# Adding x to read-back row tiles: accumulating transfers issued by GpSimd in place of GpSimd's additions

## Chip, cores and metric

The kernel runs on one core of a Trainium2 chip. The metric is the device time of one execution in microseconds (us), lower is better. Engines are called PE (TensorE), DVE (VectorE), ACT (ScalarE), POOL (GpSimd) and SP (SyncE).

## What is computed

x is (2, 1024, 2048) fp32, the context is (2, 2048, 2048) fp32. A quantised product is added to x, and then a linear layer with 3-bit weights is added to that sum:

```
x = x + fake_quant(layernorm(x)) @ fake_quant(ctx)
w = block_dequantize_3bit(weight_q3, weight_norm).reshape(2048, 2048)
x = x + einsum('bsi,oi->bso', layernorm(x), w) + bias
```

The first line's result is called x1 here. Its own "x +" is the addition that the change moves.

## The kernel before

The 2048 rows of both batches are 16 row tiles of 128 rows (NT = 16), numbered y = 0 to 15; a row tile is 128x2048 fp32, 1 MB. Output columns are cut into four slices of 512 (N = 512, NC = 4). Four PSUM banks acc0 to acc3 are used in turn (I = 4).

**First product.** Stages s = 0 to 7 take one batch and one slice of columns each, in two halves h = 2s and 2s+1 of four row tiles. ACT and DVE round the context slice of stage s+1 while PE multiplies stage s: SP loads it in quarters of 1 MB (next_ctx, numbered v, two for each half), ACT rounds a quarter (L437), DVE finishes it (take_ctx, L665) and raises u2_ready. At the head of a stage PE waits for all four quarters and sums them (L1041). DVE drains each bank (finish_x1, L685) into one of four resid tiles, and SP stores it to a scratch tensor in HBM (L228, 256 KB). finish_x1 waits until the store of the previous half from the same resid tile has landed (stored[i]). What is stored at this point is the product alone, without x.

**Read back.** x is added when whole rows are read back. For tiles 0 to 3, SP loads rows into y0_in, which lies in W (load_y0, L235), between the stores and context loads of halves 7 to 9, all on SP's one queue. POOL loads halves of x into the tile rows (load_half, L386), adds them in four pieces of 512 columns (L397), counts them in x_added, and saves the sum to the scratch tensor (save_x1, L380). DVE takes the row statistics of tile 0 in half 10, of tile 1 in half 11, and of tiles 2 and 3 in half 12 (y_partial, L689), each after the x_added of its tile.

**Second product.** Weights are unpacked by DVE and ACT, slice by slice, and PE multiplies row tiles 0 to 3 with slices 0 to 3 (output tiles 0 to 15), then row tiles 4 to 15, four output tiles each (16 to 63). Each output tile is 16 times three matmuls (L1081 to L1083). Row tiles 4 to 15 pass through two buffers, full and scratch (y_in): SP loads (L243, L325), POOL loads x in pieces of 512 columns (load_piece, L407), adds (L418) and saves (L380). DVE then takes statistics (y_stats, L689), ACT computes the normalised rows (L502), DVE takes the remainder (take_y, L719 and L721, which overwrites the buffer and so waits for x1_saved), and ACT issues the transposing transfer that fills yT (L510). SP reads the saved rows again, 256 KB at a time, as the residual of the output (load_resid2, L333), after x1_saved. DVE adds the residual and the bank (residual L947, finish_out L953). y_stats and take_y stand between the drains in DVE's order, so a late x_added also holds up the drains behind it. PE waits for a free bank: output tile n needs the drain of tile n - 4.

Where the order comes from: every engine's program is written out by hand, and each runs its own in order.

Of the kernel before, what the change touches and what calls it, by code (L numbers as in the profile page):

```python
# [4 lines left out]
P = 128  # L5
B, M, D = 2, 1024, 2048
N = 512
NC = D // N
T = D // P
RT = M // P  # L10
NT = B * RT
I = 4
# [13 lines left out]
UNITS = T // 2  # L26
# [5 lines left out]
def build(nc, x, ctx, s1, z1, s2, z2, wq, wn, bias, out):  # L32
    fp32, fp16, i32, i16, u8 = (mybir.dt.float32, mybir.dt.float16, mybir.dt.int32,
                                mybir.dt.int16, mybir.dt.uint8)
    ALU = mybir.AluOpType
    ACT = mybir.ActivationFunctionType
    AX = mybir.AxisListType
    x_rows = x.rearrange("b m n -> (b m) n")
# [4 lines left out]
    with stack:  # L43
# [3 lines left out]
        def sem(name):  # L47
            return stack.enter_context(nc.semaphore(name))
# [19 lines left out]
        y0_in = W[:, NC - 1].rearrange("p a t n -> p (a t n)").bitcast(fp32).rearrange("p (a n) -> p a n", a=I)  # L68
# [5 lines left out]
        rows = sb("rows", [P, 2, D], fp16)  # L74
# [19 lines left out]
        scratch = sb("scratch", [P, 5 * N], fp32)  # L94
# [8 lines left out]
        codes2 = rows[:, :].rearrange("p a n -> p (a n)").bitcast(i32).rearrange("p (b a n) -> p b a n", b=2, a=2)  # L103
        norms_2 = sb("norms_2", [P, NC, P], fp32)
        bias_0 = wtmp[:, 0:N]
        x_half = rows[:, :].bitcast(fp32)
        x_piece = [scratch[:, 4 * N:5 * N], norms_2[:, :].rearrange("p o n -> p (o n)")]

        spare = W[:, NC - 1].rearrange("p a t n -> p (a t n)").bitcast(fp32)
        wf3 = spare[:, 0:4 * N].rearrange("p (b a n) -> p b a n", b=2, a=2)  # L110
# [70 lines left out]
        shift_ready = sem("shift_ready")  # L181
        spread_done = sem("spread_done")
        spread_ready = sem("spread_ready")
        half_loaded = [sem(f"half_loaded{j}") for j in range(2)]
        piece_loaded = [sem(f"piece_loaded{j}") for j in range(2)]
        x_added = sem("x_added")
        x1_saved = [sem(f"x1_saved{i}") for i in range(I)]
        xstat_link = sem("xstat_link")
        x_rounded = sem("x_rounded")
# [177 lines left out]
        @block.gpsimd  # L367
        def _(pool):
            pool.memset(ones_h[:, :], 1.0).then_inc(const_set, 1)
            pool.memset(ident_h[:, :], 0.0).then_inc(ident_clear, 1)  # L370
            pool.memset(ident_f[:, :], 0.0).then_inc(ident_clear, 1)
            pool.wait_ge(ident_clear, 2)
            for m in (ident_h, ident_f):
                pool.affine_select(out=m[:, :], in_=m[:, :], compare_op=ALU.not_equal, fill=1.0, base=0,
                                   pattern=[[-1, P]], channel_multiplier=1).then_inc(const_set, 1)
            pool.wait_ge(amax_ready, 1)
            pool.partition_all_reduce(gmax, amax, P, bass.bass_isa.ReduceOp.max).then_inc(gmax_ready, 1)

            def save_x1(y, src):
                pool.dma_start(x1_rows[y * P:(y + 1) * P, :], src).then_inc(x1_saved[y % I], 16)  # L380

            def load_half(q):
                i, a = q // 2, q % 2
                if q >= 2:
                    pool.wait_ge(x_added, 2 * (q - 1))
                pool.dma_start(x_half[:, a], x_rows[i * P:(i + 1) * P, a * D // 2:(a + 1) * D // 2]).then_inc(half_loaded[a], 16)  # L386

            pool.wait_ge(u1T_done, 2 * NT)
            load_half(0)
            load_half(1)  # L390
            for i in range(I):
                pool.wait_ge(y0_loaded[i], 16)
                for c in range(NC):
                    a, k = c // 2, c % 2
                    pool.wait_ge(half_loaded[a], 16 * (i + 1))
                    part = y0_in[:, i, c * N:(c + 1) * N]
                    pool.tensor_tensor(part, part, x_half[:, a, k * N:(k + 1) * N], ALU.add).then_inc(x_added, 1)  # L397
                    if k == 1 and i + 1 < I:
                        load_half(2 * i + a + 2)
                pool.wait_ge(x_added, NC * (i + 1))  # L400
                save_x1(i, y0_in[:, i])

            def load_piece(q):
                y, c = I + q // NC, q % NC
                if q >= 2:
                    pool.wait_ge(x_added, I * NC + q - 1)
                pool.dma_start(x_piece[q % 2], x_rows[y * P:(y + 1) * P, c * N:(c + 1) * N]).then_inc(piece_loaded[q % 2], 16)  # L407

            pool.wait_ge(wl_ready, NC * UNITS)
            load_piece(0)  # L410
            load_piece(1)
            for y in range(I, NT):
                y_row = y_in[y % 2]
                pool.wait_ge(x1_loaded[y % 2], 16 * ((y - I) // 2 + 1))
                for c in range(NC):
                    q = (y - I) * NC + c
                    pool.wait_ge(piece_loaded[q % 2], 16 * (q // 2 + 1))
                    pool.tensor_tensor(y_row[:, c * N:(c + 1) * N], y_row[:, c * N:(c + 1) * N], x_piece[q % 2],  # L418
                                       ALU.add).then_inc(x_added, 1)
                    if q + 2 < (NT - I) * NC:  # L420
                        load_piece(q + 2)
                pool.wait_ge(x_added, (y + 1) * NC)
                save_x1(y, y_row)


        @block.scalar
# [183 lines left out]
        def _(dve):  # L610
# [96 lines left out]
                TS(small[:, 6, cols], small[:, 3, cols], -1.0, None, ALU.mult).then_inc(ystat_link, 1)  # L707

            def y_stats(g, i):
                dve.wait_ge(x_added, (g * I + i + 1) * NC)  # L710
                y_partial(y_in[i % 2], i, True)
                y_scale((i,), g * (I * YL) + (i - 3) * YL)

# [118 lines left out]
            for s in range(B * NC):  # L832
# [7 lines left out]
                def step(j):  # L840
# [19 lines left out]
                    elif s == 0:  # L860
                        finish_x1(h, 0, s)
                        take_ctx(3, 0, 1, 2)
                        finish_x1(h, 1, s)
                        x_scale(4)
                        take_ctx(3, 1, 1, 3)
                        finish_x1(h, 2, s)
                        take_x(4, 0)
                        x_partial(5, 0)
                        take_x(4, 1)
                        x_partial(5, 1)  # L870
                        finish_x1(h, 3, s)
                    elif s in (1, 2):
                        if h < 5:
                            x_scale(h + 3)
                        else:
                            weights_scale()
                        take_ctx(h + 2, 0, s + 1, j * 2)
                        if h < 4:
                            x_partial(h + 4, 0)
                        finish_x1(h, 0, s)  # L880
                        if h == 5:
                            weights_in(0)
                        finish_x1(h, 1, s)
                        if h < 5:
                            take_x(h + 3, 0)
                        take_ctx(h + 2, 1, s + 1, j * 2 + 1)
                        if h < 4:
                            x_partial(h + 4, 1)
                        finish_x1(h, 2, s)
                        if h < 5:  # L890
                            take_x(h + 3, 1)
                        finish_x1(h, 3, s)
                    elif s < B * NC - 1:
                        take_ctx(h + 2, 0, s + 1, j * 2)
                        finish_x1(h, 0, s)
                        if s <= NC:
                            y_tiles = ()
                        elif s == NC + 1:
                            y_tiles = (j,)
                        else:  # L900
                            y_tiles = (2, 3) if j == 0 else ()
                        for i in y_tiles:
                            dve.wait_ge(x_added, (i + 1) * NC)
                            y_partial(y0_in[:, i], i, i == I - 1)
                        finish_x1(h, 1, s)
                        take_ctx(h + 2, 1, s + 1, j * 2 + 1)
                        finish_x1(h, 2, s)
                        weights_unit(n, 0, (s - WPREP) // 2)
                        finish_x1(h, 3, s)
                        weights_low(n, 0, n * 2, wf)  # L910
                        if s == B * NC - 2 and j == 0:
                            y_scale(range(I), 0)
                    else:
                        if j == 0:
                            take_y(0, 0)
                            finish_x1(h, 0, s)
                            finish_x1(h, 1, s)
                            take_y(0, 1)
                            finish_x1(h, 2, s)
                            weights_in(1)  # L920
                            finish_x1(h, 3, s)
                        else:
                            finish_x1(h, 0, s)
                            finish_x1(h, 1, s)
                            take_y(0, 2)
                            finish_x1(h, 2, s)
                            finish_x1(h, 3, s)
# [252 lines left out]
```

## Time and profile before

| | us |
|---|---|
| median of 3 runs | 969.34 (968.31 to 969.91) |
| the profiled execution, its own time | 971.4 |
| its span, first to last instruction | 969.6 |

Busy time, as a share of the span: PE 96%, DVE 54%, PE weight loads 45%, ACT 25%, POOL 13%. The granted TensorE clock is 0.996 of full speed, the upper of its two levels (2.4 GHz). A busy PE that never waits can't be made faster by moving additions; what can be changed is whether it comes to wait. The stretches that matter are 186 to 245 us, in which tiles 0 to 3 are read back, and 420 us onward, in which tiles 4 to 15 are.

### The profile page before, as it was taken

To read this page: it belongs to the slowest core of one execution; us is meant where nothing else is said; L and a number is where in the kernel's file an instruction comes from. 1 tells how busy PE (TensorE), PEld (TensorE's weight loads), DVE (VectorE), ACT (ScalarE), POOL (GpSimd) and SP (SyncE) were. 2 spreads that over 40 slices of the span, in tenths; PEclk is the share of its full clock that TensorE was granted. 3 is DMA by queue.
4 is the path that set the end of the run, shared out by engine and by line. 5 is a ranking of instruction groups with operands and counts; after the bars stand their busy time and mean duration, and the time that the engine had idled before them with its cause. 6 is when DMAs were issued, how large, how long until landed. Compare 5 with 4: busy or idle time off the path is not lost.

```text
span 969.6 us, 11799 instructions
## 1 busy us (share of the span) xinstructions
PE 931.2 (96%) x4856; PEld 434.0 (45%) x4856; DVE 520.3 (54%) x938; ACT 245.4 (25%) x166; POOL 128.2 (13%) x146
## 2 busy tenths in 40 slices
PE   0799999999999999999999999999999999999998
PEld 0354454444444444444444444444444444444443
DVE  5778945678879986937444542515335152431111
ACT  3798675243543221201111101101010110100000
POOL 0000000262000000024323213030230302000000
PEclk9899999999999999999999999999999999999999
DMA  7888976898479531247786846545465653433110
GB/s 294 325 299 333 329 247 225 291 393 346 163 158 170 118 87 45 65 152 216 198 216 202 219 141 167 148 166 142 140 166 137 193 132 123 93 70 77 48 43 32
DMA packets 129688, 172.27 MB, mean 178 GB/s; under 512 B 76144, under 2 KB 78192, under 8 KB 123376
## 3 DMA queue, kind: packets, MB, share of 16 engines
q1 hardware_dynamic: 56016, 121.39, 39.0%
q0 software_dynamic: 7296, 33.56, 9.8%
q10 hardware_dynamic: 66336, 16.78, 9.8%
q8 instruction: 26, 0.43, 0.2%
q14 instruction: 14, 0.11, 0.0%
HBM read 104.60 MB, written 50.33 MB: 160 GB/s over the span
## 4 chain that ended last, share of the span: by engine, by line
PE 87%; DVE 5%; DMA 4%; issue 2%; ACT 2%; SPq 0%; DVEq 0%; ACTq 0%
PE acc L1081 22%; PE acc L1082 22%; PE acc L1083 22%; PE acc L1048 19%; DMA W<-in_x 2%; DMA resid<-x_scratch 2%; DVE bn_x L631 2%; ACT full L445 1%; PE psC L1041 1%; ACT full L437 1%; ACT W L452 0%; PE tpA L1018 0%; DVE W L771 0%; PE tpW L1056 0%; PE tpB L1018 0%
## 5 line engine op out<-in xcount | busy, mean ns | idle before, releaser
L1081 PE MATMUL acc<-W,yT 128*128 128x512 f16 x1024 | 388.1, 379 | 0.0
L1082 PE MATMUL acc<-W,yT 128*128 128x512 f16 x1024 | 388.1, 379 | 0.0
L1083 PE MATMUL acc<-W,yT 128*128 128x512 f16 x1024 | 388.1, 379 | 0.0
L1048 PE MATMUL acc<-W 128*128 128x512 f16 x1024 | 231.3, 383 | 0.0
L953 DVE SCALAR_TENSOR_TENSOR resid<-acc,drv,resid 128x512 f32<-128x512 f32 x64 | 48.1, 752 | 306.5 <-PE acc L1083 305.7
L1083 PEld LDWEIGHTS acc<-W,yT 128*128 128x128 f16 x1024 | 100.2, 98 | 120.9
L1081 PEld LDWEIGHTS acc<-W,yT 128*128 128x128 f16 x1024 | 100.2, 98 | 120.6
L1082 PEld LDWEIGHTS acc<-W,yT 128*128 128x128 f16 x1024 | 100.2, 98 | 120.6
L1048 PEld LDWEIGHTS acc<-W 128*128 128x128 f16 x1024 | 98.8, 99 | 119.6 <-issue 6.2
L437 ACT ACTIVATE full<-yT,par,drv 128x2048 int16<-128x2048 f32 x32 | 66.9, 2089 | 16.8 <-DVE W L665 9.2
L502 ACT ACTIVATE rows<-full,small 128x2048 f16<-128x2048 f32 x6 | 23.2, 3864 | 188.4 <-DMA yT<-rows 139.3
L502 ACT ACTIVATE rows<-scratch,small 128x2048 f16<-128x2048 f32 x6 | 23.2, 3870 | 185.8 <-DMA yT<-rows 160.9
L685 DVE SCALAR_TENSOR_TENSOR resid<-acc,drv,misc 128x512 f32<-128x512 f32 x64 | 47.3, 745 | 28.6 <-PE acc L1048 24.7
L947 DVE SCALAR_TENSOR_TENSOR resid<-resid,rowadd,misc 128x512 f32<-128x512 f32 x60 | 46.6, 777 | 1.5 <-DMA resid<-x_scratch 1.5
L407 POOL DMA_DIRECT2D scratch<-in_x x24 | 13.9, 577 | 199.2 <-DVE W L771 192.4
L631 DVE BATCH_NORM_STATS2 bn_x<-W 128x6 f32<-128x512 f32 x64 | 39.4, 680 | 1.1 <-DMA W<-in_x 1.1
L665 DVE TENSOR_SCALAR W<-full,drv 128x2048 f16<-128x2048 int16 (+1 forms) x32 | 26.2, 820 | 20.6 <-ACT full L437 20.6
L445 ACT ACTIVATE full<-W,small 128x2048 int16<-128x2048 f32 x16 | 33.5, 2094 | 11.0 <-issue 6.5
L1018 PE MATMUL tpA<-ident_h,rows 128*128 128x128 f16 x128 | 10.6, 230 | 26.1 <-DVE rows L659 22.4
L418 POOL TENSOR_TENSOR full<-full,scratch 128x512 f32<-128x512 f32 x12 | 15.9, 1321 | 142.6 <-DMA full<-x_scratch 125.6
L418 POOL TENSOR_TENSOR scratch<-scratch 128x512 f32<-128x512 f32 x12 | 15.4, 1287 | 135.3 <-DMA scratch<-x_scratch 121.7
L480 ACT ACTIVATE W<-full 128x1024 f16<-128x1024 f32 x16 | 16.9, 1057 | 59.8 <-DVE full L785 59.8
(131 smaller groups left out, 589.9 us busy)
## 6 DMA issues: line engine op xcount, KB each, us to landing
yT<-in_ctx SPq DMA_DIRECT2D x32, 1024.0 KB, 7.6
W<-in_x SPq DMA_DIRECT2D x16, 1024.0 KB, 9.7
x_scratch<-resid SPq DMA_DIRECT2D x64, 256.0 KB, 5.0
resid<-x_scratch SPq DMA_DIRECT2D x64, 256.0 KB, 4.2
out<-resid SPq DMA_DIRECT2D x64, 256.0 KB, 2.5
full<-x_scratch SPq DMA_DIRECT2D x6, 1024.0 KB, 7.3
scratch<-in_x POOLq DMA_DIRECT2D x24, 256.0 KB, 3.8
scratch<-x_scratch SPq DMA_DIRECT2D x6, 1024.0 KB, 7.0
```

What stands on the lines that cost most here:

```text
L418: pool.tensor_tensor(y_row[:, c * N:(c + 1) * N], y_row[:, c * N:(c + 1) * N], x_piece[q % 2], ALU.add).then_inc(x_added, 1)
L437: act.activation(ctx_q, ctx_in[:, slot], ACT.Relu, bias=par[:, 3:4], scale=inv2).then_inc(ctx_rounded, 1)
L445: act.activation(x_q, x_in[:, slot], ACT.Relu, bias=small[:, 6, a:a + 1], scale=small[:, 5, a:a + 1]).then_inc(x_rounded, 1)
L502: act.activation(y_part(g, i, 0), by_slice(src), ACT.Identity, bias=small[:, 6, i:i + 1], scale=small[:, 5, i:i + 1]).then_inc(yh_ready, 1)
L631: last = nc.vector.bn_stats(bn_x[:, a, c, :], x_in[:, slot, c * N:(c + 1) * N])
L685: STT(resid[:, i], acc[i][:, :], s12, column_term(s), ALU.mult, ALU.add).then_inc(tile_done, 1)
L947: STT(resid[:, i], resid[:, i], rowadd[:, bass.ds(n, 1)], bias_part, ALU.add, ALU.add).then_inc(resid_ready, 1)
L953: STT(resid[:, i], acc[i][:, :], wexp, resid[:, i], ALU.mult, ALU.add).then_inc(tile_done, 1)
L1048: last = nc.tensor.matmul(acc[i][:, :], u1T_rows(s // NC, r, None)[:, t * P:(t + 1) * P], u2[:, s % 2, t, :], start=(t == 0), stop=(t == T ...
L1081: nc.tensor.matmul(acc[bank][:, :], yh, wh, start=(t == 0), stop=False)
L1082: nc.tensor.matmul(acc[bank][:, :], yh, wl, start=False, stop=False)
L1083: last = nc.tensor.matmul(acc[bank][:, :], yl, wh, start=False, stop=(t == T - 1))
```

## The change

POOL no longer loads x into a tile of its own and adds. It issues one transfer for each row tile, whose source is x in HBM and whose destination is the row tile in SBUF, with accumulation by addition. The buffers x_half and x_piece, their semaphores and the 64 additions go. x_added becomes one semaphore for each of four tile slots, raised by 16 when the transfer lands. Two waits for buffers go as well (u1T_done and wl_ready ahead of the first loads of x).

```
+            def add_x(y, dst):
+                pool.dma_start(dst, x_rows[y * P:(y + 1) * P, :], accum_op=ALU.add).then_inc(x_added[y % I], 16)
+
             for i in range(I):
                 pool.wait_ge(y0_loaded[i], 16)
-                for c in range(NC):
-                    a, k = c // 2, c % 2
-                    pool.wait_ge(half_loaded[a], 16 * (i + 1))
-                    part = y0_in[:, i, c * N:(c + 1) * N]
-                    pool.tensor_tensor(part, part, x_half[:, a, k * N:(k + 1) * N], ALU.add).then_inc(x_added, 1)
-                    if k == 1 and i + 1 < I:
-                        load_half(2 * i + a + 2)
-                pool.wait_ge(x_added, NC * (i + 1))
-                save_x1(i, y0_in[:, i])
+                add_x(i, y0_in[:, i])
+                if i > 0:
+                    pool.wait_ge(x_added[i - 1], 16)
+                    save_x1(i - 1, y0_in[:, i - 1])
+            pool.wait_ge(x_added[I - 1], 16)
+            save_x1(I - 1, y0_in[:, I - 1])
...
             for y in range(I, NT):
-                y_row = y_in[y % 2]
                 pool.wait_ge(x1_loaded[y % 2], 16 * ((y - I) // 2 + 1))
...
+                add_x(y, y_in[y % 2])
+                pool.wait_ge(x_added[y % I], 16 * (y // I + 1))
+                save_x1(y, y_in[y % 2])
```

The order on SP, ACT, DVE and PE stays; on DVE only the semaphore of the waits for x_added is another one. On POOL, at the read-back of tiles 0 to 3 (W is y0_in, rows holds the halves of x, x_scratch is the scratch tensor), there stood before:

```order
L386 DMA rows<-in_x 128x1024 x2
L397 ISA
L397 TENSOR_TENSOR W<-W,rows 128x512 x2
L386 DMA rows<-in_x 128x1024
L397 TENSOR_TENSOR W<-W,rows 128x512 x2
L386 DMA rows<-in_x 128x1024
L380 DMA x_scratch<-W 128x2048
```

and now, for all four tiles:

```order
14 L379 DMA W<-in_x 128x2048 x2
15 L376 DMA x_scratch<-W 128x2048
16 L379 DMA W<-in_x 128x2048
17 L376 DMA x_scratch<-W 128x2048
18 L379 DMA W<-in_x 128x2048
19 L376 DMA x_scratch<-W 128x2048 x2
```

The transfer of a tile is issued ahead of the save of the tile before it, and each save waits for its own tile's transfer. On POOL in the second product, for one row tile in the buffer full:

```order
L418 TENSOR_TENSOR full<-full,scratch 128x512
L407 DMA scratch<-in_x 128x512
L418 TENSOR_TENSOR full<-full,norms 128x512
L407 DMA norms<-in_x 128x512
L418 TENSOR_TENSOR full<-full,scratch 128x512
L407 DMA scratch<-in_x 128x512
```

The same place now, two row tiles:

```order
20 L379 DMA full<-in_x 128x2048
21 L376 DMA x_scratch<-full 128x2048
22 L379 DMA scratch<-in_x 128x2048
23 L376 DMA x_scratch<-scratch 128x2048
```

Here the transfer and the save of one tile follow each other, and the next tile's transfer comes behind the save.

## Rows read from the trace of the kernel before

**Rows 1.** The page: busy us (share of the span) xinstructions.

```profile
PE 931.2 (96%) x4856; PEld 434.0 (45%) x4856; DVE 520.3 (54%) x938; ACT 245.4 (25%) x166; POOL 128.2 (13%) x146
```

**Rows 2.** PE's waits from 142 us on: waiter, releaser, total us, times, longest.

```profile
PE psC L1025 <- issue: 1.6, 1, 1.6
PE tpA L1032 <- DVE W L745: 1.0, 1, 1.0
PE psC L1025 <- DVE norms L738: 0.5, 1, 0.5
```

**Rows 3.** The page: DMA queue, kind: packets, MB, share of 16 engines.

```profile
q1 hardware_dynamic: 56016, 121.39, 39.0%
q0 software_dynamic: 7296, 33.56, 9.8%
q10 hardware_dynamic: 66336, 16.78, 9.8%
```

**Rows 4.** Windows: PE, PEld, DVE, ACT, POOL busy us (count), PEclk, DMA share, GB/s.

```profile
186.00:228.00 42.00, 42.00 (x295) 20.27 (x292) 32.03 (x35) 12.26 (x10) 29.01 (x26) 1.00 1.03 390
228.00:245.00 17.00, 17.00 (x91) 7.50 (x90) 14.24 (x21) 10.65 (x9) 0.00 (x0) 1.00 0.66 257
```

**Rows 5.** DMA issues, 186 to 210 us: count, KB each, median us to landing.

```profile
W<-x_scratch SPq DMA_DIRECT2D x3, 1024.0 KB, 12.3
yT<-in_ctx SPq DMA_DIRECT2D x3, 1024.0 KB, 14.7
rows<-in_x POOLq DMA_DIRECT2D x4, 512.0 KB, 7.2
x_scratch<-W POOLq DMA_DIRECT2D x2, 1024.0 KB, 10.7
x_scratch<-resid SPq DMA_DIRECT2D x7, 256.0 KB, 9.4
```

**Rows 6.** Lines L228 at 209.65 us (store (9, 3)) and L235 at 202.31 (rows of tile 3).

```profile
DMA to landing us min/median/max: 18.5/18.5/18.5
...
DMA to landing us min/median/max: 17.4/17.4/17.4
```

**Rows 7.** Timeline of DVE, 221 to 250 us: start us, us, instruction [idle before].

```profile
224.07 1.53 DVE L765 TENSOR_SCALAR scratch<-scratch 128x512 int32<-128x512 int32 x1
...
228.27 0.75 DVE L685 SCALAR_TENSOR_TENSOR resid<-acc,drv,misc 128x512 f32<-128x512 f32 x1 [0.46 <-issue]
...
230.92 0.75 DVE L665 TENSOR_SCALAR W<-full,drv 128x2048 f16<-128x2048 int16 x1 [0.76 <-ACT full L437]
...
235.33 0.74 DVE L665 TENSOR_SCALAR W<-full,drv 128x2048 f16<-128x2048 int16 x1
...
244.58 4.83 DVE L689 BATCH_NORM_STATS2 bn<-W 128x6 f32<-128x512 f32 x8
```

**Rows 8.** The chain in order of time: start us, us, what.

```profile
238.14 0.98 PE psC L1041 x16
...
375.25 0.45 PE tpW L1032 x8
...
966.00 0.23 PE acc L1083
```

**Rows 9.** Timeline of POOL, row tile 4 (full), its first and last addition.

```profile
428.82 1.26 POOL L418 TENSOR_TENSOR full<-full,scratch 128x512 f32<-128x512 f32 x1 [7.75 <-DMA scratch<-in_x]
...
436.38 1.26 POOL L418 TENSOR_TENSOR full<-full,norms 128x512 f32<-128x512 f32 x1 [0.48 <-DMA norms<-in_x]
```

**Rows 10.** Line L510, window 454 to 455: row tile 4's transposing transfer.

```profile
L510 ACTq DMA_TRANSPOSE yT<-rows x1: 5376/5376/5376, 454.2 to 454.2; - x1
...
DMA to landing us min/median/max: 7.3/7.3/7.3
```

**Rows 11.** Line L380, window 438 to 439: row tile 4's save.

```profile
DMA to landing us min/median/max: 5.9/5.9/5.9
```

**Rows 12.** Timeline of DVE, 415 to 530 us: drain of output tile 12.

```profile
460.02 0.75 DVE L953 SCALAR_TENSOR_TENSOR resid<-acc,drv,resid 128x512 f32<-128x512 f32 x1
```

More of the change, by code:

```diff
@@ L105, in build @@
         bias_0 = wtmp[:, 0:N]
-        x_half = rows[:, :].bitcast(fp32)
-        x_piece = [scratch[:, 4 * N:5 * N], norms_2[:, :].rearrange("p o n -> p (o n)")]
         spare = W[:, NC - 1].rearrange("p a t n -> p (a t n)").bitcast(fp32)
@@ L183, in build @@
         spread_ready = sem("spread_ready")
-        half_loaded = [sem(f"half_loaded{j}") for j in range(2)]
-        piece_loaded = [sem(f"piece_loaded{j}") for j in range(2)]
-        x_added = sem("x_added")
+        x_added = [sem(f"x_added{i}") for i in range(I)]
         x1_saved = [sem(f"x1_saved{i}") for i in range(I)]
@@ L380, in save_x1 @@
                 pool.dma_start(x1_rows[y * P:(y + 1) * P, :], src).then_inc(x1_saved[y % I], 16)
[L382 to L390, printed above, removed]
+            def add_x(y, dst):
+                pool.dma_start(dst, x_rows[y * P:(y + 1) * P, :], accum_op=ALU.add).then_inc(x_added[y % I], 16)
@@ L401, in _ @@
-                save_x1(i, y0_in[:, i])
[L403 to L411, printed above, removed]
+                add_x(i, y0_in[:, i])
+                if i > 0:
+                    pool.wait_ge(x_added[i - 1], 16)
+                    save_x1(i - 1, y0_in[:, i - 1])
@@ L412, in _ @@
+            pool.wait_ge(x_added[I - 1], 16)
+            save_x1(I - 1, y0_in[:, I - 1])
             for y in range(I, NT):
-                y_row = y_in[y % 2]
                 pool.wait_ge(x1_loaded[y % 2], 16 * ((y - I) // 2 + 1))
[L415 to L421, printed above, removed]
@@ L422, in _ @@
-                pool.wait_ge(x_added, (y + 1) * NC)
-                save_x1(y, y_row)
+                add_x(y, y_in[y % 2])
+                pool.wait_ge(x_added[y % I], 16 * (y // I + 1))
+                save_x1(y, y_in[y % 2])
         @block.scalar
@@ L709, in y_stats @@
             def y_stats(g, i):
-                dve.wait_ge(x_added, (g * I + i + 1) * NC)
+                dve.wait_ge(x_added[i], 16 * (g + 1))
                 y_partial(y_in[i % 2], i, True)
@@ L902, in step @@
                         for i in y_tiles:
-                            dve.wait_ge(x_added, (i + 1) * NC)
+                            dve.wait_ge(x_added[i], 16)
                             y_partial(y0_in[:, i], i, i == I - 1)
```

## The prediction, made before the changed kernel ran

> **What bounds the kernel now.** I read the page first. PE is busy for 96% of the span, POOL for 13% [rows 1]. Then PE's waits from 142 us on, that is, over the whole time in which the change acts: three, of 3.1 us together, and none is released by POOL or by a row tile [rows 2]. So removing POOL's work gives PE nothing. What is left to ask is which slack lies between the additions and PE, and who else uses the DMA engines, since the work moves there. The windows answer the second: from 186 to 228 us the 16 DMA engines are full (share 1.03), from 228 to 245 us they are not (0.66) [rows 4]. The read-back of tiles 0 to 3 lies in the full stretch.
>
> **What goes.** 64 additions and 56 loads of x on POOL. They stretched DVE's work beside them: the tensor_scalar at 224.07 us took 1.53 us, where a quiet one would be shorter [rows 7]. That DVE time comes back, but the instruction behind them, the drain of tile (10, 3) at 228.27 us [rows 7], waited for a store (below), so it is worth nothing on the path. Upper bound of any gain: the 3.1 us of [rows 2], and since none of it hangs on POOL I take 0.
>
> **What comes, and its price.** 16 accumulating transfers of 1 MB. The trace of before has none, so I bound their cost in DMA-engine time. The unit is what a plain 1 MB tile takes on POOL's queue: q0 used 9.8% of 969.6 us for 33.56 MB, which is 32 tiles, so 2.97 us of all 16 engines each [rows 3]. Lower bound: one unit, as a plain load; the loads of x that go cost the same, so nothing changes. The dearest kind the trace shows is the transposing transfer on q10: the same 9.8% for half the bytes, so 2 units [rows 3]. An accumulating transfer has to fetch the destination as well as x and write once, two reads for one write, so I take 2 units, 5.9 us, and keep 1 unit and, as nothing in the trace caps it, 4 units as ends.
> The Trainium skill bears on this ("Collectives: The Full Stack", section "The bandwidth ceiling: the fold count and why AG ≠ RS ≠ AR"): an add in the DMA path is slower through its second source read, not through the adding, and runs at about half the rate of a copy. No run here shows it yet; by that rule the price is the 2 units I took.
>
> **Stretch 1, 186 to 245 us.** The transfer that matters is the store of tile (9, 3): issued at 209.65 us, landed 18.5 us later at 228.2 us [rows 6], and the drain of tile (10, 3), which reuses its resid tile, starts at 228.27 [rows 7]. Behind that drain on DVE stand weight work, a context quarter, two more drains, the statistics of tile 1 and the last context quarter, which ends at 235.33 + 0.74 = 236.07 us [rows 7]. PE starts the next stage with it at 238.14 [rows 8]. So there are 2.07 us of slack, and 0.76 us more inside the chain, a wait for ACT at 230.92 [rows 7] that a later DVE would not have: 2.8 us.
> How late does the store land? From 186 to 210 us SP issues 3 + 3 tiles and 7 quarter tiles, 7.75 units, ahead of or as that store; with some 0.7 of a context quarter in flight it is 8.45 units. POOL's queue moves 3 units of x (four halves in [rows 5] and two more) and 3 saves until then. 14.45 units in 41.5 us are 2.87 us each, which fits the 2.97. In the changed kernel POOL always has an accumulation or a save in flight or about to be. The two queues share the engines, so if both are backlogged and served alike, SP's 8.45 units take 2 x 8.45 x 2.87 = 48.5 us, from 186.3 to 234.8: 6.7 us later than 228.1. Two corrections: POOL's queue is empty at its start and once between a landing and the save behind it, for the fixed part of a transfer, 5.9 us [rows 11] less 2.97, about 3 us, of which SP gains half: 5.2. Against it, a turn of an accumulation may last longer than a turn of a copy. I take 6.0 us. The stall is 6.0 - 2.8 = **3.2 us**.
> The Trainium skill says ("DMA: Bandwidth & Descriptors", section "Queues, rings and completion order") that an engine goes round the queues packet by packet; by that an accumulating packet of double cost would get two thirds of an engine beside SP's, and the delay would be nearer the third rival's.
> A stall once here shifts everything behind it and is not given back, as PE has no idle time from there on. The statistics of tiles 2 and 3 wait for the accumulation of tile 3. Its rows land some 5 us after 202.3 + 17.4 = 219.7 us [rows 6], so its own transfer, 2 units with a save ahead of it, lands at about 245, when DVE gets there (244.58 us now [rows 7]). Covered at 2 units; at 4 units it is not (rival 3).
>
> **Stretch 2, from 420 us.** Each row tile had four additions with loads between them: tile 4 from 428.82 to 436.38 + 1.26 = 437.64 us, 8.8 us, and the first of them had waited 7.75 us, for a piece of x [rows 9], a wait that goes. An accumulation takes 5.9 of engine time + 3.0 fixed = 8.9 us, beside the end of tile 5's load some 10: it ends at 437 to 439 us. The slack: tile 4's transposing transfer lands at 454.15 + 7.3 = 461.5 us [rows 10], and PE needs it for output tile 16. PE's tiles follow without a gap from 375.25 + 0.45 = 375.70 to 966.23, 57 tiles of 10.36 us [rows 8], so tile 16 starts at 375.70 + 9 x 10.36 = 468.9: 7.4 us of slack. DVE's drain of tile 12, behind the statistics of tile 5, ends at 460.77 [rows 12] and is needed at the same 468.9, 8.1 us. From tile 4 on PE gives each row tile 4 x 10.36 = 41.4 us, so later tiles have more. So 0, and it stays 0 until a transfer takes over about 16 us. Dropping the two buffer waits gives nothing either, since the row's own load comes later.
>
> **Sum.** 971.4 + 3.2 = 974.6 us for an execution like the profiled one, a span of 972.8; against the median of 969.34 (2.1 us under the profiled execution) it is 969.34 + 3.2 = **972.5 us**.
>
> **Rivals.** Differences under 0.2% (1.9 us) can't be told from no change.
> 1. *No change*, not slower: the price is 1 to 1.5 units, or POOL's waits leave its queue empty often enough that SP's transfers keep their 64% share. Decides at a delay of the store of 2.8 + 1.9 = 4.7 us. For it: the margin between 6.0 and 4.7 is small, and every slower landing on SP's queue also delays the next accumulation, which throttles POOL. Against it: 1.03 of the engines are in use, so 3 extra units (8.6 us) must be paid by someone. Time 969.3.
> 2. *Faster*: the stretched DVE instructions and fewer small transfers (48 loads of 256 KB become 12) free something PE waits for. Only [rows 2] can be won: 966.3 at best, and its waits lie near 141 and 331 us, where POOL does nothing.
> 3. *Much slower in stretch 1*: a turn of an accumulation holds an engine twice as long, so SP gets a third beside it. Then SP's 8.45 units need, beside 3 accumulations (6 units, 3 of SP's), 2 saves (2 of SP's) and again an accumulation, about 18 to 20 units: 54 us, so the store lands 12 us late and PE stalls 9 to 10 us: 979. The same place at 4 units each: tile 3's sum lands near 274 us, 24 us after DVE gets there, of which about 16 more reach PE: near 990.
> 4. *The second stretch*: transfers over 16 us put off tile 4 and the drains; needs over 4 units. It would come with 3.
> 5. That the transfers don't accumulate on the way but POOL adds as before: no row allows it, and the time would be that of rival 1.
>
> **How the numbers follow.** Forecast case (stall of 2 to 6 us) 0.42; no change 0.38; rival 3 with 4, 0.15; faster 0.05. Slower by over 0.2% holds most of the forecast case and rival 3, 0.54; the same 0.40, with a stall just under 1.9 us; faster 0.06. The range reaches from 968.6 (no change) to 983, which holds a delay of 12 us with some left over, and leaves out the end at 4 units and most of the gain.
>
> **What would show it.** A mean of about 3 us per tile on q0 for the saves and 6 for the accumulations: q0's share from 9.8% to about 15% at the same bytes (33.56 MB). DMA share at 1.0 until about 240 us instead of 228. The store of tile (9, 3) landing near 234. A PE wait at L1041 for DVE L665 of some 3 us near 238 us, and none after 345 us. DVE's L765 near 224 us well under 1.53 us. Wrong if the store lands under 3 us late (the price or the sharing), if PE waits elsewhere (my slack), or if an accumulation of a lone tile in stretch 2 takes more than 12 us from issue to landing.

## The result, and the profile after

The changed kernel takes 978.69 us (median of five runs, 976.49 to 981.87), the kernel before 969.34. The ratio is 1.0097, with a 95% interval of 1.0074 to 1.012: slower. The profiled execution took 978.5 us, its span is 976.7 us, 7.1 more than before's 969.6. The kernel before was profiled in an execution 2.1 us over its median, so the two profiles can account for 7.1 of the 9.3 us between the medians; where the others lie is not shown.

The page of the changed kernel, the lines that answer to [rows 1] and [rows 3]:

```profile
PE 933.5 (96%) x4856; PEld 434.5 (44%) x4856; DVE 505.8 (52%) x938; ACT 245.5 (25%) x166; POOL 25.7 (3%) x42
...
q1 hardware_dynamic: 56016, 121.39, 38.2%
q0 software_dynamic: 4608, 33.56, 13.1%
q10 hardware_dynamic: 66336, 16.78, 9.3%
```

POOL's busy time fell from 128.2 to 25.7 us and DVE's from 520.3 to 505.8. Neither bought anything. POOL's queue moves the same 33.56 MB as before, but its share of the DMA engines rose from 9.8% to 13.1%.

PE's waits from 142 us on in the changed kernel, against [rows 2] (columns as there):

```profile
PE psC L1011 <- DVE W L635: 5.6, 1, 5.6
PE psC L995 <- issue: 1.6, 1, 1.6
PE tpA L1002 <- DVE W L715: 0.6, 1, 0.6
```

One wait is new: the sum over a context slice at the head of a stage, released by DVE's last context quarter. PE's timeline shows it, and what follows it:

```profile
243.12 1.90 PE L1011 MATMUL psC<-W,ones_h 128*32 128x512 f16 x16 [5.64 <-DVE W L635]
244.95 5.68 PE L1018 MATMUL acc<-W 128*128 128x512 f16 x16
```

Sixteen matmuls of one output tile took 5.68 us here, 3.63 before. The windows (columns as in [rows 4]) say why: the granted clock was not full.

```profile
186.00:228.00 42.00, 42.00 (x292) 20.25 (x291) 20.11 (x31) 12.11 (x9) 5.21 (x7) 1.00 1.02 330
228.00:245.00 17.00, 11.36 (x61) 4.63 (x60) 9.80 (x15) 5.14 (x3) 0.87 (x2) 0.92 1.04 356
245.00:280.00 35.00, 35.00 (x167) 14.99 (x164) 30.11 (x60) 20.68 (x14) 0.00 (x0) 0.94 0.54 182
```

The two long windows hide how far it fell: read in steps of half a us, the granted clock was 0.50, the lower of the two levels, from 242.5 to 249 us, and 1.00 again from 249.5 on. It fell near the end of the 5.64 us in which PE stood idle, and rose some 6 us after PE had started again.

The DMA engines, 0.66 in use from 228 to 245 us before, are now full there (1.04), and in the stretch ahead of it they carry 330 GB/s in place of 390 at the same share.

The 7.1 us as a sum, from the chain in order of time of the two kernels. Changed kernel:

```profile
275.20 0.98 PE psC L1011 x16
...
295.10 0.45 PE tpW L1002 x8
308.45 15.24 DMA resid<-x_scratch
...
339.17 0.45 PE tpW L1002 x8
```

Kernel before, the same places:

```profile
267.06 0.98 PE psC L1041 x16
...
286.96 0.45 PE tpW L1032 x8
300.30 16.25 DMA resid<-x_scratch
...
332.04 0.45 PE tpW L1032 x8
```

The stage that began at 238.14 us before [rows 8] lasted to 267.06, 28.92 us; the one that began at 243.12 lasted to 275.20, 32.08 us, so 3.2 us went to the lower clock. The wait of 5.6 and those 3.2 make 8.8. The changed kernel had been 0.7 us ahead at that point, so it is 8.1 us behind at 275.20. It is still 8.1 behind at 295.10 and 7.1 behind at 339.17, since in the chain a load of a residual took 1.0 us less, and PE's waits at that place are 0.6 us against 1.5 [rows 2]. From there on nothing is lost or won.

Where the wait came from, on DVE's timeline of the changed kernel (columns as in [rows 7]):

```profile
224.05 0.75 DVE L655 SCALAR_TENSOR_TENSOR resid<-acc,drv,misc 128x512 f32<-128x512 f32 x1 [6.86 <-DMA x_scratch<-resid]
...
228.61 0.43 DVE L735 TENSOR_SCALAR scratch<-scratch 128x512 int32<-128x512 int32 x1
...
230.51 0.75 DVE L655 SCALAR_TENSOR_TENSOR resid<-acc,drv,misc 128x512 f32<-128x512 f32 x1 [0.34 <-issue]
...
241.65 0.75 DVE L655 SCALAR_TENSOR_TENSOR resid<-acc,drv,misc 128x512 f32<-128x512 f32 x1 [4.58 <-issue]
242.32 0.75 DVE L635 TENSOR_SCALAR W<-full,drv 128x2048 f16<-128x2048 int16 x1
```

and the landings of the two stores that matter, lines L224 at 201.3 us (store (9, 1)) and at 224.8 us (store (10, 1)):

```profile
DMA to landing us min/median/max: 22.7/22.7/22.7
...
DMA to landing us min/median/max: 16.7/16.7/16.7
```

The drain of tile (10, 1) waited 6.86 us for the store of (9, 1), which landed at 224.0 us; before it had landed at 216.7 (201.9 + 14.8) and the drain stood at 217.8. So the store of (10, 1) was issued late as well, landed at 241.5, and the drain of (11, 1) waited for that one. The last context quarter stands behind it. On DVE before, the drain of (11, 1) was here:

```profile
234.66 0.75 DVE L685 SCALAR_TENSOR_TENSOR resid<-acc,drv,misc 128x512 f32<-128x512 f32 x1
```

It now comes 7.0 us later (241.65). Of these the 2.07 us of slack that the prediction found ahead of PE's next stage are taken off, and the stage begins 5.0 us later (243.12 against 238.14). The drain of (10, 3), on which the prediction had built, started at 230.51, 2.2 us later than before.

### The profile page after: what moved, and what is told of

It is laid out like the page before. It is cut to its first block, busy times and chain, and to the rows that moved or that the text cites. A ratio compares the mean times of both kernels' runs of the same rounds, so it can differ in the third digit from the quotient of the medians.

```text
span 976.7 us, 11677 instructions
## 1 busy us (share of the span) xinstructions
PE 933.5 (96%) x4856; PEld 434.5 (44%) x4856; DVE 505.8 (52%) x938; ACT 245.5 (25%) x166; POOL 25.7 (3%) x42
## 3 DMA queue, kind: packets, MB, share of 16 engines
q0 software_dynamic: 4608, 33.56, 13.1%
## 4 chain that ended last, share of the span: by engine, by line
PE 83%; DMA 7%; DVE 5%; issue 2%; ACT 2%; SPq 0%; DVEq 0%; ACTq 0%
PE acc L1051 22%; PE acc L1052 22%; PE acc L1053 22%; PE acc L1018 16%; DMA x_scratch<-resid 4%; DMA W<-in_x 2%; DVE bn_x L601 2%; DMA resid<-x_scratch 2%; ACT full L415 1%; ACT full L407 1%; PE psC L1011 1%; DVE W L741 0%; DVE resid L655 0%; PE tpA L988 0%; PE tpB L988 0%
## 5 line engine op out<-in xcount | busy, mean ns | idle before, releaser
L1053 PEld LDWEIGHTS acc<-W,yT 128*128 128x128 f16 x1024 | 100.2, 98 | 120.9
L407 ACT ACTIVATE full<-yT,par,drv 128x2048 int16<-128x2048 f32 x32 | 66.9, 2090 | 16.2 <-DVE W L635 8.6
L917 DVE SCALAR_TENSOR_TENSOR resid<-resid,rowadd,misc 128x512 f32<-128x512 f32 x60 | 44.6, 743 | 0.0
L415 ACT ACTIVATE full<-W,small 128x2048 int16<-128x2048 f32 x16 | 33.5, 2092 | 10.2 <-issue 5.5
L635 DVE TENSOR_SCALAR W<-full,drv 128x2048 f16<-128x2048 int16 (+1 forms) x32 | 23.9, 748 | 20.6 <-ACT full L407 20.6
L659 DVE BATCH_NORM_STATS2 bn<-full 128x6 f32<-128x512 f32 x24 | 14.8, 679 | 23.1 <-DMA full<-in_x 23.1
L450 ACT ACTIVATE W<-scratch 128x1024 f16<-128x1024 f32 x8 | 8.5, 1057 | 64.7 <-DVE scratch L737 64.7
L691 DVE TENSOR_TENSOR rows<-scratch,rows 128x2048 f16<-128x2048 f32 x6 | 21.7, 3617 | 0.2
```

Source lines behind the costliest of these rows:

```text
L407: act.activation(ctx_q, ctx_in[:, slot], ACT.Relu, bias=par[:, 3:4], scale=inv2).then_inc(ctx_rounded, 1)
L415: act.activation(x_q, x_in[:, slot], ACT.Relu, bias=small[:, 6, a:a + 1], scale=small[:, 5, a:a + 1]).then_inc(x_rounded, 1)
L450: act.activation(W[:, c, 0, bass.ds(t, 2), :], src, ACT.Copy).then_inc(wh_ready, 1)
L917: STT(resid[:, i], resid[:, i], rowadd[:, bass.ds(n, 1)], bias_part, ALU.add, ALU.add).then_inc(resid_ready, 1)
L1053: last = nc.tensor.matmul(acc[bank][:, :], yl, wh, start=False, stop=(t == T - 1))
```

## Experiments

All ran beside the kernel before on the same chip; its median was 969.1 to 969.5 in each group.

**Which stretch.** The two halves of the change, each alone. e1: tiles 0 to 3 by accumulating transfers, the rest by additions (shortened; what stands in brackets is not code):

```
             for y in range(I, NT):
-                add_x(y, y_in[y % 2])
+                (four load_piece / tensor_tensor steps, as before)
```

> Row tiles 0 to 3 by accumulating transfers as in the changed kernel, row tiles 4 to 15 by GpSimd's additions as before. Theory (stretch 1: the accumulations fill the DMA engines between 186 and 245 us, SyncE's stores land late, the drains and the last context quarter come late, PE waits once): the whole loss is here, 977 to 980 us, a PE wait of 4 to 7 us at the head of a stage near 238 us. Rival (stretch 2: the accumulations or their serial order from 420 us on cost the time): at or near 969 us.

Measured: 979.66 us, ratio 1.0103 (1.0086 to 1.012). e2 is the reverse (shortened in the same way):

```
             for i in range(I):
-                add_x(i, y0_in[:, i])
+                (load_half and four tensor_tensor steps, as before)
```

> The other half alone: row tiles 0 to 3 by GpSimd's additions, 4 to 15 by accumulating transfers. Theory: no change, 968 to 970.5 us, no wait of PE after 345 us. Rival (stretch 2): 975 us or more.

Measured: 969.21 us, ratio 0.9998 (0.9989 to 1.0008). The whole loss is in the first four transfers; the other twelve are free. The longest waits of PE in e1, DVE's timeline and the start of PE's next stage:

```profile
PE acc L1038 <- DVE resid L675: 4.6, 1, 4.6
PE psC L1031 <- DVE W L655: 1.7, 1, 1.7
PE psC L1015 <- issue: 1.6, 1, 1.6
PE psC L1052 <- DVE misc L662: 1.3, 1, 1.3
```

```profile
226.72 0.75 DVE L675 SCALAR_TENSOR_TENSOR resid<-acc,drv,misc 128x512 f32<-128x512 f32 x1 [8.06 <-DMA x_scratch<-resid]
...
237.98 0.75 DVE L675 SCALAR_TENSOR_TENSOR resid<-acc,drv,misc 128x512 f32<-128x512 f32 x1 [8.24 <-issue]
...
244.29 0.75 DVE L675 SCALAR_TENSOR_TENSOR resid<-acc,drv,misc 128x512 f32<-128x512 f32 x1 [0.72 <-issue]
```

```profile
238.78 5.31 PE L1038 MATMUL acc<-W 128*128 128x512 f16 x16 [4.60 <-DVE resid L675]
245.75 1.05 PE L1031 MATMUL psC<-W,ones_h 128*32 128x512 f16 x16 [1.65 <-DVE W L655]
```

The wait is at another place than in the changed kernel. The drain of (10, 2), at 226.72, waited for the store of (9, 2). Then the store of (9, 3), issued at 209.6, took 28.3 us (L228, 18.5 before [rows 6]), and the drain of (10, 3) stood at 237.98. So the place that the prediction named does bind, in this kernel, and PE first waits for that drain's bank. The drain of (11, 1), at 244.29, waited another 0.72 us for the store of (10, 1). Which of half 9's stores takes the delay differs between the profiles of these kernels, one execution of each.

The two runs also give the price. q0's share was 10.7% of 978.2 us in e1, 104.7 us, against 95.0 before; the 9.7 us more are four transfers, 2.4 each, so 5.4 us for an accumulation. In e2 12.5% of 966.8 us is 120.9, 25.9 more for twelve, 5.1 us each. In the changed kernel 127.9, 32.9 more for sixteen, 5.0 us each. e3 below, in which four of the sixteen are plain, gives 4.7 us each. The shares have one decimal, so a price read from four transfers is good to 0.2 us or so. That is 1.6 to 1.8 of the 2.97 us of a plain tile.

**Engine time, or accumulation, or order.** e3 keeps the changed kernel's order and waits, but the four transfers overwrite:

```
-                add_x(i, y0_in[:, i])
+                pool.dma_start(y0_in[:, i], x_rows[i * P:(i + 1) * P, :]).then_inc(x_added[i], 16)
```

> The changed kernel, but the transfers of x into row tiles 0 to 3 overwrite instead of accumulating (the product is left out of these rows). Same bytes of x, same order and waits on GpSimd. Theory (an accumulation takes some 1.7 times a plain transfer's time on the DMA engines, and that time is what delays the stores): back to 969 to 971.5 us, q0's share down by about 0.9 points. Rival (the order: whole tiles of 1 MB in one piece and a save behind each next transfer, whatever its kind): 976 us or more.

Measured: 969.5 us, ratio 1.0005 (0.9996 to 1.0015). No wait of PE from 142 us on. q0's share is 12.5% of 966.6 us, 0.6 points below the changed kernel's and not 0.9: 7.1 us less for four transfers. e4 adds bytes to e3, into an idle buffer, to bring the engine time back without accumulating. Like e3 it leaves the product out of these rows; its first transfer also waits for u1T_done again, and ACT's first normalised rows wait for the last of the added loads:

```
+                if i > 0:
+                    pool.wait_ge(extra_loaded, 16 * i)
+                pool.dma_start(rows[:, :].rearrange("p a n -> p (a n)").bitcast(fp32)[:, 0:3 * N],
+                               x_rows[i * P:(i + 1) * P, 0:3 * N]).then_inc(extra_loaded, 16)
```

> As the run with plain transfers, with a second plain load of 768 KB of x into an idle buffer beside each of the four, so that each row tile again takes some 1.75 units of the DMA engines, without any accumulation. Theory (only engine time counts): the loss comes back, 975 to 980 us. Rival (accumulating itself holds back the queue beside it in a way that bytes don't): 969 to 972 us.

Measured: 977.32 us, ratio 1.0084 (1.0068 to 1.0101). The loss is back, 8.0 of the 9.3 us. q0's share, 13.2% of 974.9 us, is 128.7 us, against 127.9 in the changed kernel, so the engine time is matched. PE's two longest waits, at the same places as in e1, and the windows:

```profile
PE acc L1026 <- DVE resid L663: 2.8, 1, 2.8
PE psC L1019 <- DVE W L643: 1.7, 1, 1.7
```

```profile
186.00:228.00 42.00, 42.00 (x293) 20.20 (x291) 21.71 (x33) 14.88 (x11) 5.98 (x11) 1.00 1.02 413
228.00:245.00 17.00, 12.57 (x62) 4.94 (x61) 8.94 (x15) 2.37 (x2) 0.54 (x1) 0.90 1.00 397
```

413 GB/s, against 330 in the changed kernel, at the same full engines: an accumulation moves fewer counted bytes in its time, but what hurts its neighbours is the time. The share of the queues in 186 to 228 us, changed kernel and then kernel before:

```profile
q1 hardware_dynamic: 3237, 8.58, 54.2%
q0 software_dynamic: 720, 5.24, 47.9%
```

```profile
q1 hardware_dynamic: 3985, 10.02, 63.7%
q0 software_dynamic: 1296, 6.29, 38.4%
```

SP's queue falls from 64% to 54% of the engines and moves 8.58 MB in place of 10.02. In e3 it has 62.2% and 10.10 MB, in e4 52.5% and 8.62 MB: plain loads of the same engine time take as much from it as accumulations do.

**Moving the last quarter ahead of the drain.** e5, in half 11 on DVE:

```
+                        if s == NC + 1 and j == 1:
+                            take_ctx(h + 2, 1, s + 1, j * 2 + 1)
                         for i in y_tiles:
                             dve.wait_ge(x_added[i], 16)
                             y_partial(y0_in[:, i], i, i == I - 1)
                         finish_x1(h, 1, s)
-                        take_ctx(h + 2, 1, s + 1, j * 2 + 1)
+                        if not (s == NC + 1 and j == 1):
+                            take_ctx(h + 2, 1, s + 1, j * 2 + 1)
```

> The changed kernel with one edit on VectorE: in half 11 the last context quarter is finished ahead of the statistics of tile 1 and the drain of tile (11, 1), not behind them. Theory (PE's wait hangs on that quarter only because it stands behind a drain that waits for the late store of tile (10, 1)): ScalarE ends the quarter at 236.2 us, so PE's wait of 5.6 us falls under 1 us and so do the some 3 us at the lower clock behind it: 969.5 to 972 us. Rival (the quarter's own load, which landed at about 230 us, or the banks behind it bind next): 974 us or more, with a wait of PE on a bank near 242 us.

Measured: 981.12 us, ratio 1.0122 (1.0102 to 1.0142). It is no better than the changed kernel; that it is worse can't be told, as the two intervals overlap. The time lies on the rival's side, but both theory and rival named other places for the wait. PE's waits and timeline:

```profile
PE psC L1035 <- DVE misc L642: 8.8, 1, 8.8
PE psC L998 <- issue: 1.6, 1, 1.6
PE psC L1014 <- DVE W L635: 0.6, 1, 0.6
```

```profile
238.27 1.05 PE L1014 MATMUL psC<-W,ones_h 128*32 128x512 f16 x16 [0.58 <-DVE W L635]
239.25 3.63 PE L1021 MATMUL acc<-W 128*128 128x512 f16 x16
251.64 0.61 PE L1035 MATMUL psC<-misc,ones_h 128*128 128x512 f16 x1 [8.77 <-DVE misc L642]
```

The wait for the quarter is gone as expected (0.58), but one output tile later PE wants the shift row (L642), which DVE computes behind all four drains of half 11, and the last of these started only at 249.04. So the quarter was only the first thing in a DVE queue that ran late as a whole: moving this one instruction in it cured nothing.

**Spreading the crowd.** e6 leaves the accumulations and moves two loads of rows on SP's queue:

```
+Y0_AFTER = [(7, 3), (8, 1), (9, 1), (10, 1)]
...
+                    if (h, i) in Y0_AFTER:
+                        load_y0(Y0_AFTER.index((h, i)))
```

In the changed kernel the four loads stand behind the stores (7, 3), (8, 1), (8, 3) and (9, 1).

> The changed kernel with the loads of the rows of tiles 2 and 3 one half later on SyncE's queue (after stores (9, 1) and (10, 1) instead of (8, 3) and (9, 1)). Theory (a backlog of 10 us or so that can be spread, since the engines are idle for a third of the time from 245 us on): the store of (9, 1) lands under 16 us after its issue instead of 22.7, and PE waits under 2 us: 969.5 to 972.5 us. Rival (the work is only moved and the later stores of halves 10 and 11 take the delay instead, the statistics of tile 3 come late): 975 us or more.

Measured: 969.55 us, ratio 1.0006 (0.9994 to 1.0017). The store of (9, 1) lands 13.1 us after its issue, and PE has one wait left from 142 us on, of 0.5 us. Its windows show where the work went:

```profile
228.00:245.00 17.00, 17.00 (x92) 7.48 (x90) 11.71 (x19) 7.46 (x7) 1.96 (x3) 1.00 1.03 349
245.00:280.00 35.00, 35.00 (x175) 15.63 (x174) 31.48 (x53) 15.86 (x9) 0.00 (x0) 1.00 0.68 209
```

From 245 us on the DMA engines are 0.68 in use, 0.54 in the changed kernel. Up to 245 us they are as full as in the changed kernel (1.03 from 228 us on, and 1.04 from 186 to 228). So full engines alone do not cost PE anything: what changed is which transfers stand ahead of the stores of half 9 or beside them. With each load its tile's accumulation and save go later too, as they wait for it, and these runs don't tell the parts from one another. e8 moves only tile 3's rows, `Y0_AFTER = [(7, 3), (8, 1), (8, 3), (10, 1)]`:

> The changed kernel with only the rows of tile 3 loaded later (behind store (10, 1)), tile 2's where they were. Theory (it is the backlog ahead of the stores of half 9 that counts, and each tile moved out takes some of it): a part of the loss, 970 to 975 us, the store of (9, 1) landing 16 to 20 us after its issue. Rival (any one load out of the crowd cures it, or both are needed): 969.5 us or less, or 977 us or more.

Measured: 970.1 us, ratio 1.0013 (1.0001 to 1.0024). Moving one tile recovers nine tenths of the loss, more than the theory's middle; what is left can barely be told from nothing. The store of (9, 1) lands 16.2 us after its issue, within the 16 to 20 expected. e7 is e5 and e6 together:

> Both edits together. Theory: no wait of PE at the stage near 238 us, 968.5 to 970.5 us, as the kernel before, and not under it by over 2 us, since that one loses nothing there either. Rival (something else of the change costs time): 973 us or more.

Measured: 969.38 us, ratio 1.0001 (0.999 to 1.0012). e9, the control, is e6's edit on the kernel before:

> The kernel before, with the rows of tiles 2 and 3 loaded later, as a control of the edit that took the loss away. Theory (the edit gives nothing of its own, because the kernel before has no wait of PE to win there): 968 to 970.5 us. Rival (the edit would have made any kernel faster, and hides a cost of the accumulations that remains): 966 us or less.

Measured: 969.43 us, ratio 1.0000 (0.9991 to 1.001). So e6's edit does not hide a cost behind a gain of its own. None of these versions beats the kernel before, and [rows 2] says that there was little to win.

**How the delay reaches PE.** e10 keeps every transfer where it is in the changed kernel, but drains half 10 into the idle tile rows, so that no drain of half 10 waits for a store of half 9. Shown is the store; the waits on stored[i] behind half 10 count one less, and ACT's first normalised rows wait for the four stores:

```
-                sp.dma_start(x1_rows[...], resid[:, i]).then_inc(stored[i], 16)
+                src, done = (first4[:, i], half10[i]) if h == 10 else (resid[:, i], stored[i])
+                sp.dma_start(x1_rows[...], src).then_inc(done, 16)
```

> The changed kernel, all accumulations where they are, but half 10's four output tiles are drained into the idle tile rows and stored from there, each with a semaphore of its own, so that no drain of half 10 waits for the stores of half 9. The same transfers, the same crowd on the DMA engines. Theory (PE's wait comes through these waits of a drain for an earlier store from the same resid tile, and through nothing else): the drains of half 10 follow PE by a microsecond or two, no wait of PE over 1 us near 238 to 250 us, 968.5 to 971.5 us. Rival (the late context quarters bind by themselves: the last one landed at 229.7 us in the changed kernel, or the banks of half 11 behind the stores of half 9): 974 us or more.

Measured: 973.89 us, ratio 1.0067 (1.0039 to 1.0094): half of the loss is gone, half is not. Eight of the ten executions took 973.3 to 974.4 us, two took 980.2 and 985.1; these two have no profile. PE's waits, DVE and ACT:

```profile
PE psC L1018 <- DVE W L639: 2.6, 1, 2.6
PE psC L1002 <- issue: 1.6, 1, 1.6
PE psC L1039 <- DVE misc L646: 1.3, 1, 1.3
```

```profile
224.57 0.75 DVE L662 SCALAR_TENSOR_TENSOR rows<-acc,drv,misc 128x512 f32<-128x512 f32 x1 [0.44 <-PE acc L1025]
...
240.05 0.75 DVE L639 TENSOR_SCALAR W<-full,drv 128x2048 f16<-128x2048 int16 x1 [7.83 <-ACT full L410]
```

```profile
237.93 2.09 ACT L410 ACTIVATE full<-yT,par,drv 128x2048 int16<-128x2048 f32 x1 [10.72 <-DMA yT<-in_ctx]
```

The drains now follow PE (the last of half 10 at 224.57, released by PE). But the context quarter that PE needs last landed only at 237.9 us (229.7 in the changed kernel), and that is the second way in which SP's late queue reaches PE. The theory's "through nothing else" was wrong: with the first way closed, the second binds, at a smaller delay.

## Why the prediction was right or wrong

**The bound, the stretch, the direction: right.** The kernel became slower, POOL's 102 us of freed time gave nothing, and the loss lies in stretch 1 alone (e1, e2). 978.69 us lies in the range, but outside the forecast case, a stall of 2 to 6 us; the range holds it because it was stretched for the third rival. Stretch 2 costs nothing, and an accumulation there lands 7.7 us after its issue at best, 8.4 in the median and 10.2 at most; the prediction had 8.9.

**The price: close.** 2 units were taken, 1.6 to 1.8 were measured. The Trainium skill's rule ("Collectives: The Full Stack", section "The bandwidth ceiling: the fold count and why AG ≠ RS ≠ AR") that the second source read halves the rate leans the right way and somewhat too far: a rate of 0.55 to 0.63 of a plain load's here. e3 and e4 show that the price is what acts, and that a plain load of the same engine time does the same harm.

**The sharing: about as assumed.** The two queues were taken as served alike; SP's got 54.2% and POOL's 47.9%. The third rival, an engine held two thirds of the time by accumulations, didn't occur. Its time, 979 us, is the one that came, but by luck: it had the store of (9, 3) land 12 us late, and that store was 2.2 us late.

**The step that failed is the stall: 3.2 us by way of the store of (9, 3) were forecast, 9.3 us were measured (7.1 in the profiled execution), and in the changed kernel they came by another store.** Three terms make it up.
- The path. In the changed kernel the store of (9, 3) landed 2.2 us later than before (209.0 + 21.4 = 230.4 against 228.2). That is under the 3 us which the prediction itself had named as a sign of being wrong, and less than its slack of 2.8: by its own subtraction the stall would have been nothing. The store of (9, 1) was 7.3 us later, and it was not in the sum. From it the delay went through two turns, (9, 1) to (10, 1) to (11, 1): with its drain late, the store of (10, 1) was issued 6.3 us later (224.8 against 218.5), and that one landed 6.9 us later (241.5 against 234.6). Why (9, 1) takes the delay in this kernel and (9, 3) in e1 is open.
- The delay and the slack. In e1, where the path is the forecast one, the store of (9, 3) was 9.7 us late (237.9 against 228.2), not 6.0, and PE's next stage began 7.6 us later (245.75 against 238.14). So the slack was 2.1 us and not 2.8. The 2.07 us at the end were there, in the changed kernel too, but the 0.76 us for ACT could not be won back, as the drain of (11, 1) then waited 0.72 us for the store of (10, 1).
- The lower clock behind the wait was not in the sum at all: 3.2 us in the profiled execution, as much as the whole stall that was forecast. The kernel before had no wait here to show it.

**No change, at 0.40.** Its condition, a delay of the store of (9, 3) under 4.7 us, was met in the changed kernel, and the kernel became slower all the same. So it is the path that misled here. But the margin was real: with one tile's rows moved (e8), the kernel is at 970.1.

**Shown in the profile as forecast:** q0's share up at the same bytes (13.1%, forecast about 15%), the DMA engines full until 245 us (forecast 240), one new PE wait at L1011 for DVE L635 near 238 us and none behind 345 us, DVE's tensor_scalar back from 1.53 to 0.43 us [rows 7]. Not as forecast: the store of (9, 3) landed at 230.4, not near 234.

## What to carry to other kernels

An accumulating transfer takes an engine's work away and gives the DMA engines 1.6 to 1.8 times a plain load. That was free where they had room (12 of 16 transfers, at a DMA share of 0.72 from 420 to 600 us and less behind it) and cost more than it looked where they were full, so read the DMA share of the stretch before moving an addition there, and then what stands in line ahead of the transfers that others wait for. A full queue harms PE through whatever reuses a buffer whose store is still under way; look for the reuse with the least slack, and then for the next one behind it, since closing one way leaves the other (e10). Moving one or two large loads out of the crowd won back the whole loss or nearly so; the one instruction that was moved on the engine that waits (e5) won nothing.

## What the runs showed of the hardware that was not expected

- A wait of PE can cost more than its length, in clock. After 5.6 us in the changed kernel the granted clock was 0.92 and 0.94 in the two windows, and the stage took 3.2 us longer. In e1, after 4.6 us, the window of 228 to 245 us had 0.90 and the next output tile took 5.31 us in place of 3.63; in e5, after 8.8 us, that of 245 to 280 had 0.85. The length of the wait alone doesn't decide it: after 2.8 us in e4 the window of 228 to 245 us had 0.90 and the next output tile took 5.31 us too, while after 2.6 us in e10 both windows had 1.00 and it took 3.63.
- An accumulating transfer takes 0.87 us to issue on GpSimd, the plain save beside it 0.55 us, in the second product. At 25.7 us of busy time that is of no weight here.
- The delay that a crowd of transfers causes does not fall on the same store each time: (9, 1) with 22.7 us in the changed kernel and 22.4 in e5, (9, 3) with 28.3 us in e1, 26.5 in e4 and 27.8 in e10. What decides this was not tried.
